# The running sum over a mixture of experts: VectorE in place of GpSimd

## The diff under test

The seven additions leave GpSimd's queue. VectorE gets the same addition, with the same waits and signals, as `add_chosen(e)`. It stands in VectorE's queue behind the fourth piece of the next expert, for e = 1 to 7, while `choose(e)` stands ahead of the third. The last one, for expert 7, comes behind the very last piece, ahead of `choose(8)`.

```diff
@@ gpsimd
             pool_ln(pool, "l5")
-
-            for e in range(1, EXPERTS):
-                pool.wait_ge(sem("chosen"), e + 1)
-                if e >= 2:
-                    pool.wait_ge(sem("acc"), e - 1)
-                nc.gpsimd.tensor_tensor(total, total, prod[e % 2], ALU.add).then_inc(sem("acc"), 1)
@@ vector
+            def add_chosen(e):
+
+                dve.wait_ge(sem("chosen"), e + 1)
+                if e >= 2:
+                    dve.wait_ge(sem("acc"), e - 1)
+                nc.vector.tensor_tensor(total, total, prod[e % 2], ALU.add).then_inc(sem("acc"), 1)
+
@@ vector
                 if k % HC == 2:
                     choose(k // HC - 1)
                 split_hidden(k)
+                if k % HC == 3 and k > 2 * HC:
+                    add_chosen(k // HC - 1)
             choose(EXPERTS)
```

## The computation

```python
# xf: 512 tokens x 128
eid = argmax(softmax(xf @ router_w + router_b))
rank = position of the token among those of its expert
valid = rank < C                                  # C = 160
buf = zeros((E, C, D)).at[eid, pos].add(xf * vmask)
h = relu(einsum('ecd,edh->ech', buf, w1) + b1)    # E = 8, H = 512
y = einsum('ech,ehd->ecd', h, w2) + b2
y_tok = y[eid, pos] * vmask
yov = relu(xf @ ow1 + ob1) @ ow2 + ob2
out = y_tok + yov * (1.0 - vmask)
```

## The kernel as it stood

| what | value |
| --- | --- |
| median of 3 runs | 705.07 us (703.87 to 709.19) |
| profiled execution, its own time | 708.92 us |
| span of the profiled execution | 707.1 us |
| mean granted clock | 0.98 of full |
| TensorE busy over the span | 637.2 us, 90% |
| VectorE busy | 528.6 us, 75% |
| ScalarE busy | 406.9 us, 58% |
| GpSimd busy | 80.6 us, 11% |
| the experts in the profile | about 646 to 704 us |

### Profiler output for the unedited kernel

How to read it: one execution, slowest core, us unless ns; L and a number is a source line. 1 busy time by engine, 2 the same in 40 slices (tenths; PEclk the granted TensorE clock), 3 DMA queues, 4 the chain that set the end, 5 groups by cost and what they waited for, 6 DMA issues and landing times.

```text
span 707.1 us, 13755 instructions
## 1 busy us (share of the span) xinstructions
PE 637.2 (90%) x5715; PEld 397.1 (56%) x5715; DVE 528.6 (75%) x817; ACT 406.9 (58%) x503; POOL 80.6 (11%) x86
## 2 busy tenths in 40 slices
PE   3687989999989889999999999999999999888997
PEld 3543555666657534355666666666666666544332
DVE  4556788886455665979889898989898955167997
ACT  1332777789313123466776777777777788512553
POOL 2702830000010000000000000000000000730121
PEclk9998899999999879999999999999999999999999
DMA  9303400000130000000000000000000000800000
GB/s 227 63 1 75 111 17 2 1 2 1 49 105 1 1 0 1 0 2 1 2 1 2 1 2 1 2 1 2 2 1 2 2 2 3 267 0 1 2 0 16
DMA packets 25687, 17.22 MB, mean 24 GB/s; under 512 B 14084, under 2 KB 23556, under 8 KB 25604
## 3 DMA queue, kind: packets, MB, share of 16 engines
q1 hardware_dynamic: 25621, 16.30, 8.8%
HBM read 16.02 MB, written 0.26 MB: 23 GB/s over the span
## 4 chain that ended last, share of the span: by engine, by line
PE 54%; DVE 22%; issue 4%; ACT 4%; POOL 2%; DMA 1%; SPq 0%; DVEq 0%; ACTq 0%; POOLq 0%
PE PS L349 6%; PE PS L350 6%; PE PS L351 6%; DVE Pl L526 6%; PE PS L324 6%; PE PS L364 5%; PE PS L368 5%; PE PS L366 4%; DVE mx L534 3%; PE PS L836 2%; POOL ctxNl L754 2%; DVE Ql L1329 2%; DVE pool L570 2%; PE PS L404 2%; PE PS L762 1%
## 5 line engine op out<-in xcount | busy, mean ns | idle before, releaser
L526 DVE TENSOR_TENSOR Pl<-pool,Ph 128x1024 f16<-128x1024 f32 (+1 forms) x136 | 169.6, 1247 | 31.7 <-ACT Ph L481 31.0
L534 DVE TENSOR_REDUCE mx<-PS 128x1 f32<-128x401 f32 (+1 forms) x272 | 152.1, 579 | 34.7 <-PE PS L324 33.2
L472 ACT ACTIVATE pool<-PS 128x1024 f32<-128x1024 f32 (+1 forms) x136 | 139.0, 1022 | 60.2 <-PE PS L351 55.9
L481 ACT ACTIVATE Ph<-pool 128x1024 f16<-128x1024 f32 (+1 forms) x136 | 143.7, 1056 | 46.2 <-PE PS L368 44.5
L364 PE MATMUL PS<-ctxNh,Ph 128*128 128x97 f16 (+1 forms) x1088 | 158.1, 206 | 12.5 <-DVE pool L570 8.8
L368 PE MATMUL PS<-ctxNh,Pl 128*128 128x97 f16 (+1 forms) x1088 | 157.7, 207 | 0.0
L366 PE MATMUL PS<-ctxNl,Ph 128*128 128x96 f16 (+1 forms) x1088 | 157.3, 205 | 0.0
L364 PEld LDWEIGHTS PS<-ctxNh,Ph 128*128 128x128 f16 (+1 forms) x1088 | 105.8, 97 | 35.1 <-issue 14.5
L366 PEld LDWEIGHTS PS<-ctxNl,Ph 128*128 128x128 f16 (+1 forms) x1088 | 105.6, 97 | 13.2
L349 PE MATMUL PS<-Qh,ctxTh 104*128 104x512 f16 (+3 forms) x272 | 104.8, 385 | 1.5 <-DVE Qh L539 1.3
L368 PEld LDWEIGHTS PS<-ctxNh,Pl 128*128 128x128 f16 (+1 forms) x1088 | 105.5, 97 | 0.0
(11 more groups left out here) (251 smaller groups left out, 819.7 us busy)
## 6 DMA issues: line engine op xcount, KB each, us to landing
pool<-in_ctx_dram SPq DMA_DIRECT2D x8, 432.0 KB, 3.7
ctxTh<-in_L_ffn_w_dram SPq DMA_DIRECT2D x12, 256.0 KB, 5.5
pool<-in_ctx_dram SPq DMA_DIRECT2D x8, 144.0 KB
pool<-in_L_xattn_Wq_dram SPq DMA_DIRECT2D x2, 512.0 KB, 4.6
pool<-in_L_xattn_Wo_dram SPq DMA_DIRECT2D x2, 512.0 KB, 8.6
ctxTl<-in_L_ffn_w_dram SPq DMA_DIRECT2D x4, 256.0 KB, 6.0
pool<-in_L_xattn_Wkv_dram SPq DMA_DIRECT2D x2, 384.0 KB, 8.8
ch<-in_ch_dram SPq DMA_DIRECT2D x1, 552.0 KB, 8.1
```

Of the source, the lines that this page charges most:

```text
L472: nc.scalar.activation(P32[0:n, at], PS[0:n, at], ACT.Exp).then_inc(t.sem("exp"), 1)
L481: nc.scalar.activation(Ph[0:n, at], P32[0:n, at], ACT.Copy).then_inc(t.sem("p_high"), 1)
L526: nc.vector.tensor_tensor(Pl[0:n, at], P32[0:n, at], Ph[0:n, at], ALU.subtract).then_inc(t.sem("p_low"), 1)
L534: nc.vector.tensor_reduce(mx[:, b % 2, k:k + 1], o[:, 0:t.slices[k % t.ns][1]], X, ALU.max)\
```

## Measured

The edit hardly moved the run time (-0.49%).

| what | before | after |
| --- | --- | --- |
| median of 20 runs each | 707.38 us (703.09 to 712.53) | 703.38 us (700.36 to 709.77) |
| ratio | | 0.9951, 95% interval 0.9932 to 0.9970 |
| profiled execution, its own time | 708.92 us | 704.63 us |
| span of the profiled execution | 707.1 us | 702.7 us |
| first matmul of the experts to the issue of the store | 646.00 to 704.40: 58.40 us | 645.35 to 700.03: 54.68 us |

The kernel became 0.5% faster, by an interval that leaves out 1. It is 3.72 us shorter.

The account below looks back on a forecast made before the run. TensorE's 5.59 us was to bound each experts' period, with VectorE just under it at 5.54 us. Six periods give 3.0 us and the last stretch 0.7, together 3.7 us less: 701.4 us, range 698.5 to 704.5.

Parts of the forecast that it names:

- GpSimd's addition holds up the subtract: Nine experts at the kernel's end: GpSimd's running sum overlaps a VectorE subtract, which takes 1.64 us instead of 0.69, costing 0.95 us.
- VectorE's work falls to 5.54 us in a period and fits under TensorE's 5.59: Experts' period: 5.80 - 0.95 + 0.69 = 5.54 us on VectorE, under TensorE's 5.59; period about 5.6 us, 0.5 less.
- The delays do not add up: VectorE's queue: pieces are buffered and the sum stands a piece away from the choice; no separate size given.
- Six periods between the choices of experts 1 and 7: Stage of the experts: six periods, each 0.5 us shorter, give 3.0 us.
- The last stretch: End of the experts: the slow subtract shortens by another 0.95 us, of which 0.7 is counted.
- The last sum: Ahead of the last choice: the sum falls into VectorE's 0.97 us of waiting and costs nothing.
- The strongest way to the other side: Subtract slowed by something that stays: period 6.49 us, 0.39 us more, seven times, 707.8 us; no chance of its own given.

## Looking back

### Why the prediction was right

The kernel became faster by 0.5% (703.38 us against 707.38 us, ratio 0.9951, 0.9932 to 0.9970). The prediction was 3.7 us less; the traces show 3.72 us less in the stage of the experts. The main cause: an addition on GpSimd held up a subtract on VectorE, 1.64 us where it takes 0.69 us by itself, at the piece behind the choice, which had only 0.46 us to spare ahead of TensorE. So TensorE lost 0.49 us in each of six periods, and some more in the last stretch. VectorE was not full: it was busy for 5.80 of the 6.10 us and waited 0.16 us for ScalarE in each period. With the sum on VectorE, two pieces behind the choice, the period is TensorE's own, 5.60 us in place of 6.10.

The time itself came out at 703.38 us, 2.0 us above the forecast of 701.4, because the forecast was counted from 705.07 us, the median of three runs of the kernel before; over 20 runs that kernel has 707.38 us.

**GpSimd's addition holds up the subtract.** The prediction said this before the result, and two runs show it. With unrelated additions on GpSimd beside the changed kernel the subtract took 1.64 us again, the period 6.46 us, and the kernel was no longer faster than the one before (ratio 1.0018, 0.9985 to 1.0052). With fills on GpSimd in their place, writing 128x768 over the same subtract, it took 0.69 us, the period 5.60 us, the ratio 0.9938 (0.9890 to 0.9986). What matters is thus not the data, nor a chain of signals, nor that GpSimd is busy. The prediction had the two engines slowing each other; the 0.95 us are VectorE's side of it.

The Trainium skill, page SBUF — State Buffer, section Who interferes with whom, says the same in general: "A DVE instruction with two SBUF inputs contends with a GpSimd instruction that reads SBUF", not with one that only writes it, and the one that starts second stands still until the first is done. The traces agree on who waits. Before the change, the addition started at 673.74 us and ended at 675.11, the subtract started at 674.02 and ended at 675.66, that is 0.55 us after the addition. Of its 0.69 us of work it can thus have done 0.14 us at most in the 1.09 us of overlap (an estimate from these rows). Whether it stands quite still in between, as the page states, or goes on very slowly, no run here tells apart.

**VectorE's work falls to 5.54 us in a period and fits under TensorE's 5.59.** Measured: 5.46 us busy, and 5.60 us for the period, of which TensorE is busy for all. That TensorE and nothing of VectorE sets it was shown by leaving the sum out: the period stayed at 5.60 us and the stage at 54.69 us (54.68 with the sum).

**The delays do not add up, because the sum stands apart from the choice.** This is the step that was too thin. The prediction said "a piece away", where the splits of two pieces lie between, and gave it no price; it was worth more than it looked. With the same sum directly behind the choice TensorE waited at the piece behind them, for each expert, the period was 5.89 us, and 2.20 of the 3.72 us were gone. Had the place been that one, the predicted gain would have been more than twice the real one, although VectorE's work was the same and below TensorE's. Adding up busy times doesn't see this; the slack of the one piece does. With the sum directly behind the choice, the subtract behind both could have come 0.44 us later at no cost, and the sum put it off by 0.72 us; TensorE waited the difference, 0.28 us in this account and 0.27 us in the trace. The same account gives the period before the change: 0.95 us of delay against 0.46 us to spare, and 0.49 us of waiting.

**The terms of the sum.** Six periods between the choices of experts 1 and 7: 3.0 us predicted, 2.87 measured (36.63 to 33.76 us). The last stretch, from the choice of expert 7 to the issue of the store: 0.7 us predicted, 0.86 measured (7.07 to 6.21 us). Both differences come from where the cut between the two lies: with the sum in its queue VectorE reaches the later choices 0.14 us later in TensorE's period than the choice of expert 1. Counted from selector matmul to selector matmul, six periods give 3.01 us (36.63 to 33.62 us) and the rest 0.72 us (8.32 to 7.60 us). The prediction counted 0.7 of 0.95 us in the last stretch and gave no reason for it, so that the whole agrees to 0.02 us is in part luck. The last sum, predicted to fall into VectorE's 0.97 us of waiting ahead of the last choice, did: 0.37 us of waiting are left.

**The strongest way to the other side,** a subtract that stays at 1.64 us for some other reason and a period of 6.49 us, did not happen. The run with unrelated additions on GpSimd beside the sum on VectorE shows how it would have looked: 6.46 us for a period, VectorE without a wait for another engine, 60.52 us for the experts.

### What to carry to other kernels

An engine that seems idle is not free: look at what the neighbour's instructions last while it works. Here GpSimd's 1.37 us of work "elsewhere" cost VectorE 0.95 us, more than the 0.69 us of doing it itself. And when work goes to an engine that is nearly full, don't stop at the sum of its busy time: find the piece with the least slack ahead of its consumer (end of the producer to start of the consumer in the timeline), and put the new instruction behind it. In both cases measured here a delay cost what it exceeded that slack by, though the delayed engine was not full.

### What the runs showed that was not expected

The place of a 0.69 us instruction in VectorE's queue, two pieces (2.2 us of its queue) earlier or later, moved the stage by 2.20 us, while dropping the instruction altogether moved it by 0.01 us.

GpSimd was held up as well, by the cast ahead of the subtract. All its seven additions before the change, and all seven unrelated ones, start 0.18 to 0.26 us before a VectorE cast ends (the rows last 1.37 to 1.38 and 1.31 to 1.38 us), and all end 1.11 to 1.14 us behind the end of that cast: the earlier one starts, the longer it lasts. The fills of 128x768 do the same: they last 0.95 us where one starts 0.27 us before the cast ends and 0.89 us where 0.21 or 0.22 us, and all end 0.67 or 0.68 us behind its end. The cast itself is not slower (0.41 to 0.42 us). So the addition seems to wait for the cast, and the subtract for the addition. That it is the cast that holds GpSimd is read from these rows alone; no run moved GpSimd's start away from a cast.
